# A graph-attention layer on one core: the order of transpositions and loads on one DMA-issuing engine, and a row load cut in eight

**Trace summary.** The page is one execution under the profiler, slowest core; times in us unless marked ns, Lnnn a source line. Parts: engine busy times, 40 slices in busy tenths (PEclk is TensorE's granted clock), DMA queues, the critical chain, the costliest instruction groups (busy, mean ns, idle before and its releaser), DMA issues. The chain is left out here.

```text
span 1622.2 us, 55469 instructions
## 1 busy us (share of the span) xinstructions
PE 1538.5 (95%) x25049; PEld 1461.0 (90%) x25049; DVE 1538.4 (95%) x2064; ACT 1500.4 (92%) x1548; POOL 125.1 (8%) x88
## 2 busy tenths in 40 slices
PE   7788889999999999999999999999999999999995
PEld 6688889999999999999999998999989999999995
DVE  6799999999989999999999998999989999999996
ACT  6699999999999999999999998999989999999993
POOL 6300000011000110010100110000100101001200
PEclk9799999999999999999999999999999999999998
DMA  6668899999998999988999899889998999999860
GB/s 187 169 160 225 193 238 225 230 232 249 262 247 226 234 233 265 260 222 225 257 264 223 227 251 273 219 225 253 230 265 235 238 228 258 268 232 227 218 159 15
DMA packets 370671, 366.89 MB, mean 226 GB/s; under 512 B 275840, under 2 KB 301312, under 8 KB 370432
## 3 DMA queue, kind: packets, MB, share of 16 engines
q1 hardware_dynamic: 369392, 362.80, 88.9%
q10 hardware_dynamic: 1040, 0.52, 0.1%
HBM read 291.70 MB, written 4.46 MB: 183 GB/s over the span
## 5 line engine op out<-in xcount | busy, mean ns | idle before, releaser
L1092 PE MATMUL psum<-weights,maskB 128*128 128x132 f16 x12288 | 1405.7, 223 | 0.0
L1089 PE MATMUL psum<-weights,edge_cols 128*128 128x264 f16 x4096 | 1142.2, 279 | 45.3 <-DVE maskB L783 43.9
L1092 PEld LDWEIGHTS psum<-weights,maskB 128*128 128x128 fp8e4 x12288 | 1053.3, 98 | 66.9
L1097 PE MATMUL psum<-weights,maskB 128*128 128x66 f16 x4096 | 803.9, 196 | 0.0
L1095 PE MATMUL psum<-weights,maskB 128*128 128x66 f16 x4096 | 796.7, 195 | 0.0
L949 ACT ACTIVATE below<-hbig,steep 128x1024 fp8e4<-128x1024 f32 x672 | 704.5, 1142 | 33.0 <-DVE maskB L783 31.8
L949 ACT ACTIVATE below<-s_first,steep 128x1024 fp8e4<-128x1024 f32 x672 | 705.4, 1140 | 27.5 <-DVE maskB L783 26.0
L783 DVE TENSOR_TENSOR maskB<-below,edge_cols 128x2048 uint16<-128x2048 uint16 x512 | 625.8, 1222 | 48.7 <-issue 23.5
L1089 PEld LDWEIGHTS psum<-weights,edge_cols 128*128 128x128 fp8e4 x4096 | 401.8, 98 | 53.3 <-DVE maskB L783 25.8
L1097 PEld LDWEIGHTS psum<-weights,maskB 128*128 128x128 fp8e4 x4096 | 400.7, 98 | 0.0
L1095 PEld LDWEIGHTS psum<-weights,maskB 128*128 128x128 fp8e4 x4096 | 395.0, 96 | 0.0
(11 more groups left out here) (103 smaller groups left out, 385.0 us busy)
## 6 DMA issues: line engine op xcount, KB each, us to landing
region<-in_adj_dram SPq DMA_DIRECT2D x256, 1024.0 KB, 7.8
hbig<-sd_scratch SPq DMA_DIRECT2D x16, 512.0 KB, 6.5
s_first<-sd_scratch SPq DMA_DIRECT2D x12, 512.0 KB, 6.4
edge_cols<-region SPq DMA_TRANSPOSE x256, 7.6
x_res<-in_x_dram SPq DMA_DIRECT2D x8, 512.0 KB, 6.8
out_dram<-x_res SPq DMA_DIRECT2D x16, 256.0 KB, 6.5
weights<-in_x_dram SPq DMA_DIRECT2D x7, 512.0 KB, 7.1
weights<-in_x_dram ACTq DMA_DIRECT2D x1, 512.0 KB, 4.2
```

What stands on the lines that cost most here:

```text
L1089: nc.tensor.matmul(acc_u[it][:, ::2], edge_cols[:, group % 2, j, cols], weights_all[:, k, ::2], start=k == 0, stop=False, skip_group_check ...
L1092: nc.tensor.matmul(acc[it][:, h::H], maskB[:, t % NMASK, h, cols], w[:, h::H], start=False, stop=False, skip_group_check=True)
L1097: last = nc.tensor.matmul(acc[it][:, H - 1:2 * H:H], mB, w[:, H - 1::3 * H], start=False, stop=False, skip_group_check=True)
```

**Starting point.**

- time, median of 3 (lowest to highest): 1621.05 us (1616.3 to 1621.11)
- the profiled execution: its own time, its span: 1624.13 us, 1622.2 us
- busy share of the span: TensorE, VectorE, ScalarE: 95%, 95%, 92%
- packets of the hardware queue q1, share of 16 engines' span: 88.9%
- adjacency load, from issue to landing, median: 7.8 us, 256 of 1 MB
- transposition, from issue to landing, median: 7.6 us, 256
- load of `s` rows, from issue to landing, median: 6.4 and 6.5 us, 28 of 512 KB

**Computes.**

```python
def reference(x, adj, L0_gnn_W, L0_gnn_a, L0_gnn_gamma, L0_gnn_beta):   # x 8192x128 f32, adj 8192x8192 f32
    h = jnp.maximum(_layernorm(x, axis=-1), 0.0)
    # _L0_gnn_ref(h, adj, W, a, gamma, beta), 4 heads of 32:
    h = (h @ W).reshape(n, heads, head_dim)
    src = jnp.einsum('nhd,d->nh', h, a[:head_dim, 0])
    dst = jnp.einsum('nhd,d->nh', h, a[head_dim:, 0])
    e = src[:, :, None] + dst.T[None, :, :]
    e = jnp.where(e > 0, e, ALPHA * e)
    e = jnp.where(adj[:, None, :] > 0, e, NEG_INF)
    attn = jax.nn.softmax(e, axis=-1)
    out = jnp.einsum('nhm,mhd->nhd', attn, h).reshape(n, heads * head_dim)
    out = (out - mu) / jnp.sqrt(var + LN_EPS) * gamma + beta
    return x + out
```

**Change tried.** After the first five units, the transposition of a unit is issued ahead of the adjacency load that follows from the same unit's bytes, except for the first unit of a group of four, where the load stays ahead. The `s` rows are loaded in eight pieces of 256 KB instead of four of 512 KB: in block 0 at units 22 to 29, in later blocks at units 7, 10, ... 28, where it was at units 22, 24, 26 and 28. The two readers wait for twice the count, and the wait on `scaled` is kept for block 0 alone.

```diff
+    ROWS_AT = (22, 23, 24, 25, 26, 27, 28, 29), (7, 10, 13, 16, 19, 22, 25, 28)
...
-            def rows(b, h):
-
-                sp.dma_start(s_rows[b % 2][:, h], sd_dram[h, b * BI:(b + 1) * BI].partition_broadcast(P)).then_inc(rows_loaded[b % 2], 16)
+            def rows(b, piece):
+
+                h, half = divmod(piece, 2)
+                cols = slice(half * BI // 2, (half + 1) * BI // 2)
+                sp.dma_start(s_rows[b % 2][:, h, cols],
+                             sd_dram[h, b * BI:(b + 1) * BI][cols].partition_broadcast(P)).then_inc(rows_loaded[b % 2], 16)
...
                     sp.wait_ge(edges_made, u + 1)
+                    if u % GR > 0:
+                        turn(u)
                     if u + NADJ < UNITS:
                         load(u + NADJ)
-                    turn(u)
-                    if b + 1 < BLOCKS and ub in (22, 24, 26, 28):
-                        if ub == 22:
+                    if u % GR == 0:
+                        turn(u)
+                    at = ROWS_AT[0 if b == 0 else 1]
+                    if b + 1 < BLOCKS and ub in at:
+                        if ub == at[0]:
                             sp.wait_ge(hsum_copied, 1)
                             sp.wait_ge(sd_stored, 16)
-                            sp.wait_ge(scaled, 2 * WSTEPS // 2)
+                            if b == 0:
+                                sp.wait_ge(scaled, 2 * WSTEPS // 2)
                             sp.wait_ge(masks_made, b * NT + 1)
-                        rows(b + 1, (ub - 22) // 2)
+                        rows(b + 1, at.index(ub))
...
-                        dve.wait_ge(rows_loaded[b % 2], 16 * H * ((b + 1) // 2))
+                        dve.wait_ge(rows_loaded[b % 2], 32 * H * ((b + 1) // 2))
...
-                        act.wait_ge(rows_loaded[b % 2], 16 * H * ((b + 1) // 2))
+                        act.wait_ge(rows_loaded[b % 2], 32 * H * ((b + 1) // 2))
```

**After the run.** The edit saved 1.5% of the run time.

| | median us | lowest to highest |
|---|---|---|
| before | 1620.65 | 1616.3 to 1621.11 |
| changed | 1593.76 | 1593.16 to 1595.59 |

The changed kernel takes 0.9846 of the time (95% interval 0.9827 to 0.9864), 26.9 us less by the medians. The prediction had 1608 us and a range from 1599 to 1620 us: the direction was right, the size was not.

What follows compares the result with a forecast made beforehand. The prediction took TensorE, waiting for late VectorE masks, as the bound after about 260 us. Of its 19.7 us wait, the most that could go, some 13 us were expected to go, giving 1608 us, 8 times in 10 between 1599 and 1620.

Steps and rivals of the forecast that it cites:

- this transposition: Last transposition of a group, issued at 986.83 behind a 1 MB adjacency load: the longest mask wait, 4.14 us, is for it.
- little issue time is saved: On the issuing queue: the load went at 986.22 and the transposition 0.6 us later, so the exchange gains little there.
- the share of the 1 MB that now moves behind the transposition: In the DMA queue: this is what is saved, at 1 MB in roughly 4 us, as long as the longest wait.
- thin the traffic: Row pieces spread over the block lighten DMA traffic where the transposition wait stands; no separate size given.
- the sum: TensorE's waits for VectorE's mask, 320 to 1560 us: at most 19.7 us can go, some 13 us expected, giving 1608 us.
- The discount for full DMA engines: With DMA engines over 90% busy, some 13 us of TensorE's 19.7 us wait were expected to go.
- TensorE sets the pace after 260 us: From about 260 us on TensorE paces the kernel and stops only where its masks are late, 19.7 us between 320 and 1560.
- The risk that was named: Loads issued 3.5 us later may miss their deadline once a group; about 19 us lost gives 1640 us; slower 0.08.
- The first block: The first 260 us are paced by VectorE's own work and should not move.

**Why the prediction was right in its direction and wrong in its size.**

**The cause of the measured gain.** The mask of a group's first step needs all four transpositions of the group. The bytes of the last of them are made only four steps ahead of that mask (at 981.06 us for a mask that was due at 992.4), and it was queued behind a 1 MB adjacency load that nobody needed so soon. With the transposition put ahead of the load for that one unit in four, and nothing else changed, the kernel took 1592.18 us against 1620.62 us before. With it put ahead for the two units before that one, it took 1625.81 us. The prediction named this transposition, and that step was right. The traces show it for the last transposition of a group, here in groups 13 to 62 of the 64; "ready" is the moment at which VectorE could have begun the group's first mask:

| last transposition of a group | before | changed | exchanged for the last unit alone | for the second and third alone |
|---|---|---|---|---|
| issue to landing, median us | 9.2 | 7.8 | 6.9 | 9.3 |
| issued before VectorE was ready, mean us | 9.7 | 10.4 | 9.7 | 10.1 |
| landed before VectorE was ready, mean us | 0.7 | 2.6 | 2.6 | 0.5 |
| groups of 50 in which it landed too late | 18 | 5 | 10 | 16 |

The prediction also said that little issue time is saved and that the gain is the share of the 1 MB that now moves behind the transposition. With the last unit alone exchanged this is what happened: issue as before, landing 2.3 us sooner. That is half of what 1 MB takes at the profile's 226 GB/s (an estimate of 4.6 us, which the prediction rounded to 4). The median over all transpositions, 7.6 us before and 4.9 changed, hides this: it fell most through the second transposition of a group (7.1 to 3.6 us), which had landed at least 5 us before any mask needed it. The Trainium skill, page "DMA: Bandwidth & Descriptors", section "Queues, rings and completion order", says that each DMA engine takes the descriptors of one queue's ring in order. These traces agree so far as they show it: what was issued ahead of the last transposition set how late it landed, 9.2 and 9.3 us with its load ahead, 6.9 and 7.8 us with its load behind.

**The rows were a side matter.** The prediction let the spread row loads thin the traffic without giving them a price. Spread in eight pieces, with the old order, they brought 7.0 us; cut in eight but not spread, 5.4 us, with intervals that overlap. With the transposition ahead for the second to fourth unit of each group, the time is 1596.19 us with the rows as before and 1593.76 us with the rows spread, in runs made apart and with ratios to before whose intervals overlap as well. The Trainium skill, page "Perfetto Trace Analysis", section "DMA Optimizations", says that splitting may help where the DMA engines are generally idle. Here queue q1 alone filled 88.9% of their time before, and cutting gained 0.34%.

**The step that failed is the sum: "at most the 19.7 us of TensorE's wait can go", of which 13 us were taken.** Three things stand in its place.

- The discount for full DMA engines had no ground. Of the 19.7 us between 320 and 1560 us, 17.9 went. The DMA engines carried the same bytes; what changed was only which of them came first.
- TensorE's recorded wait is not a ceiling. The matmuls ahead of which TensorE waits for a mask lost 19.0 us of idle time (45.3 to 26.3), but the span lost 28.4; 9.1 us of the rest left TensorE's *busy* time (1538.5 to 1529.4 us) with the same 25,049 matmuls. Where they went can be read from the starts of the matmuls. The last matmul of a row of six is followed by the next one 30 ns after its start when no mask is awaited, but the profile lets it end 196 ns after its start. So a recorded wait leaves out 0.17 us, and a shorter one is not recorded at all. In the kernel before (start us, us, then as in the timelines above; in brackets the recorded idle time):

```profile
994.47 0.20 PE L1097 MATMUL psum<-weights,maskB 128*128 128x66 f16 x1
994.50 0.28 PE L1089 MATMUL psum<-weights,edge_cols 128*128 128x264 f16 x1
...
994.83 0.20 PE L1097 MATMUL psum<-weights,maskB 128*128 128x66 f16 x1
997.83 0.40 PE L1089 MATMUL psum<-weights,edge_cols 128*128 128x264 f16 x1 [2.81 <-DVE maskB L783]
```

From start to start, the time above 30 ns at these places is 36.5 us before (109 places over 60 ns) and 10.1 us in the changed kernel (66 places), from step 80 to the last matmul: 26.4 us less, where the recorded idle time at the same places fell by 19.0 (21.1 to 2.1). Another 1.7 us is clock: in the trace of before TensorE stood still near 996 us and then ran at half clock, which no 2 us window of the changed kernel shows between 90 us and the last matmul. Together that is 28.1 us, and this stretch became 28.2 us shorter (1267.2 to 1239.0 us). The Trainium skill, page "Perfetto Trace Analysis", section "Tensor Engine Instruction (MATMUL, LD_WEIGHTS)", says that the end of a matmul in a profile is estimated and not observed. The traces agree: the last matmul of a row has the same 0.20 us with a wait behind it and without.

- The statement that TensorE sets the pace after 260 us holds, and so the number was at fault and not the path. A row of six matmuls, an eighth of a step, takes 0.356 us from start to start (median) in both kernels, and of the changed kernel's 1239.0 us from step 80 on only 10.1 are lost between rows. VectorE has hardly more to spare: it is busy for 97% of that kernel's span, TensorE for 96%. When VectorE was given 35.3 us of useless work in eight places, the span grew by 27.9 us, 79% of it, while TensorE's recorded wait grew by 21.2 us. VectorE's own standing still is another way to a size, and a rougher one. Its 21.8 + 11.6 = 33.4 us before the mask between 320 and 1560 us give an estimate of 26.4 us at 79%, close to the 26.9 us measured. But another 6.3 us of the same waits stood under ScalarE, and 39.7 us would give 31.4; from either the new waits for loads, 6.8 us, would still have to come off. So the agreement is in part luck.

**The risk that was named was real and small.** Loads issued behind a transposition were to be late now and then. VectorE waited for them 0.0 us before and 6.8 us in the changed kernel, 12.2 us with the new order for three units of four and the rows as before, and 0.7 us with the new order for the last unit alone. Late loads ate a part of the gain and never turned it. **The first block** was to stay as it was, and did: the mask of step 48 started at 242.3 us before and at 242.1 us after.

**What to carry to other kernels.**

Where one queue carries transfers with different deadlines, find for each consumer the last transfer that it waits for, and exchange only that one with a load that has time to spare; here one exchange in four was worth all, and the other two were worth nothing or less. Judge such an exchange by the landing of that last transfer against the moment at which its consumer is ready, and not by a median over all transfers. Price TensorE's waits from the start of one matmul to the start of the next, and add the clock that is missing after them: here that gives 28.1 of 28.2 us, and the recorded idle time 19.0. A wait that the profile files under "issue" or under another engine, and that always stands at the same place of a loop, is best checked against the landing times of the transfers needed there.

**What the runs showed of the hardware.**

A pause of TensorE can cost over half as much again as its wait shows, because the clock may fall after it. Windows of the kernel before; the columns are the window, its length, busy us and instructions of PE, PEld, DVE, ACT and POOL, then TensorE's granted clock, the DMA share and GB/s:

```profile
992.00:994.00 2.00, 2.00 (x37) 1.90 (x35) 0.41 (x1) 1.95 (x2) 0.00 (x0) 1.00 1.90 329
994.00:996.00 2.00, 1.02 (x18) 0.87 (x16) 0.00 (x0) 0.00 (x0) 0.00 (x0) 1.00 0.67 169
996.00:998.00 2.00, 0.17 (x1) 0.13 (x2) 1.45 (x2) 0.19 (x1) 0.00 (x0) 0.89 0.97 387
998.00:1000.00 2.00, 2.00 (x19) 1.81 (x18) 2.00 (x3) 2.00 (x3) 0.00 (x0) 0.50 1.10 340
1000.00:1002.00 2.00, 2.00 (x28) 1.83 (x26) 2.00 (x4) 2.00 (x3) 0.00 (x0) 0.75 1.08 424
1002.00:1004.00 2.00, 2.00 (x37) 1.92 (x36) 2.00 (x4) 1.91 (x3) 0.00 (x0) 1.00 1.67 266
```

TensorE is idle for 0.98 us and then 1.83 us, 2.8 us together, and its granted clock is 1.00 up to 996 us. From 998 to 1000 us its granted clock is at the lower level, 1.2 of 2.4 GHz, with 19 matmuls where 37 are usual, and the busy column still says 2.00. The clock missing is (0.11 + 0.50 + 0.25) x 2 = 1.7 us, which no wait in the profile carries. Where VectorE was given eight pauses of about 4.4 us, four had such a dip after them and four had none, each dip again 1.7 us.

Issuing a transposition is not free for SyncE either: it took from 1.23 to 6.43 us in the trace of before, against 0.54 to 3.73 us for an adjacency load, and what is issued next waits for it.
